# Local attention of every batch by row-tiled 64x64 score blocks, with V laid out block-diagonally by head pairs

## The chip, the cores and the metric

The kernel runs on one core of one Trainium2 chip, in one launch. The metric is the device time of that core in microseconds. The core has a tensor engine (TensorE, "PE" in the profile; "PEld" is its weight load, which overlaps it), a vector engine ("DVE"), a scalar engine (ScalarE, "ACT"), GpSimd ("POOL") and a sync engine ("SP"), which issues the transfers. Each runs its own list of instructions, and they meet at semaphores. TensorE reads the on-chip memory and writes accumulation banks, eight in number; the vector and scalar engines read those banks.

## The reference

For each of 4 batches there are 128 query tokens of 512 features and 2048 context tokens. All is fp32.

```python
x = x + attention(layernorm(x), ctx, ctx)          # 16 heads of 32, 2048 keys
x = x + local_attention(layernorm(x))              # 16 heads of 32
x = x + top1_expert_ffn(layernorm(x))              # 8 experts, 1024 hidden units
# local attention: tokens 0..63 see keys 0..63, tokens 64..127 see keys 64..127;
# its output [heads, tokens, 32] is then read as [128, 512] without going back to token order
```

So the local scores of a head are two 64x64 blocks on the diagonal of a 128x128 square; the other two blocks are not used. The change is about this second line only.

## The kernel before

**Cross attention.** A batch is 16 steps t of 128 context tokens (T = 16), two of them per block of 256 tokens (BLK = 8). In a step TensorE computes `scores(n, t)` for all 16 heads (line 1014: four heads at a time in four groups of 32 rows of the array, each group k to its own bank `ps_s[k]`), then projects either K (even t, `project_k`, line 986) or V (odd t, `project_v`, line 1000) of a later context block, in three passes over split high and low parts, then weighs the V of the step before (`weigh`, line 1028, four heads side by side in groups of 32 columns of the array). The vector engine takes the maxima of the scores (line 608), ScalarE the exps with their sums (line 466, 16 of 128x128), the vector engine the reciprocals, GpSimd scales V by them (line 383). `scores(t + 1)` overwrite the four banks `ps_s`, so they wait until the exps of step t have read them (`exp_done`, line 1010). ScalarE and GpSimd also split the context (lines 476 and 374), at even t behind the exps.

**The loop.** Batch 0 runs with no local work beside it. Batches 1 to 3 are a loop over n on each engine (line 1107 on TensorE), with steps t = -3 to 12: the last three steps of batch n - 1 and the first thirteen of batch n. Into it the rest of batch n - 1 is woven by hand: `local(n - 1, place)` is called at place 2t behind the scores and at place 2t + 1 behind `weigh`, on TensorE and the vector engine alike, and what stands at which place is a table (lines 237 and 239). After the loop come steps 13 to 15 of batch 3, and `local_last(3)`, which has nothing to weave into.

**The local work in the loop.** All of it goes through one bank, `ps_m`. Place 2: output projection (line 1041), residual and norm. Place 3: transposes of the normed rows (1047). Places 4 and 5: Q and K, transposed (1058); the vector engine adds the biases, K four times into `kd` (line 648), a block-diagonal tile that holds four heads' keys side by side with zeros between. Place 6: V (1064), bias added by the vector engine (654). Places 7 to 10: the scores of four heads by one 128-row matmul with `kd` (1073), all 128x128 per head; the vector engine copies the two diagonal blocks of each to `s2` (658, 659) and at places 8 and 10 shifts eight heads by their maxima (666, 667). ScalarE's `local_exp` at step 5 writes the exps into `p_pad`, 128x128 per head with zeros off the diagonal. Place 13: sums and reciprocals (675, 677). Places 14 to 21: for each four heads, four transposes of `p_pad` (1084), a copy to `p_t` (683), four matmuls with V, which give features by tokens (1091), a copy to `attn_t` (687). Place 22: four transposes back (1098) and the scaling by the reciprocals into `o2` (693). SP then writes `o2` to memory and reads it back as `mixed` (`local_heads`, lines 256 to 263, called at b = 6 of its loop over context blocks; a `load_ctx` waits for `v_done` of the block before). Place 24: residual and second norm, with GpSimd's power instruction (366). Place 25: transposes of the normed rows (1047), which ScalarE copies behind its last exps (`take_x2`, 493), and the logits of the router (1103).

**The last batch.** `local_last` computes the local scores another way: 32 matmuls of a 32-row group each, which give the 64x64 blocks alone, into the banks `ps_s`, free by then (line 1160); the vector engine reads maxima and shifts straight from them (719, 720), ScalarE takes exps of 64 columns per head (516), and one transpose serves two heads (1173). V (line 1166) is copied by ScalarE (518) and, with its halves swapped, by the vector engine (731, 732), so that 64 matmuls of 64 rows can weigh both halves (1191); the vector engine scales from two banks (742) and adds the V bias to the residual (746). Then come the heads' transfer, the norm, the routing and eight experts of fp32 matmuls (lines 1222 and 1233).

## Time and profile before

| what | us |
|---|---|
| median of 3 runs (lowest, highest) | 859.07 (856.74, 859.36) |
| the profiled execution: its own time | 859.77 |
| its span | 858.1 |
| TensorE busy | 769.5 (90%) |
| vector engine busy | 415.3 (48%) |
| ScalarE busy | 408.9 (48%) |
| GpSimd busy | 175.8 (20%) |

The span is what the profile sees between first and last instruction; the execution's own time is 1.7 us longer. Busy times overlap across engines and are averages over stages: the attention part lasts to about 643 us of the span, the last batch's local work and the routing to about 705, the experts to 842. The mean granted clock of TensorE is 0.947 of full speed. A matmul in fp32 appears as two MATMUL records. A row of the timeline has the start in us, the duration in us, the engine, the line, the operation, output<-inputs, rows*columns of the array in use, shape of the moving operand and the count of merged instructions; a bracket tells how long the engine stood idle before and what ended it. Matmuls are pipelined, so a group's duration overlaps what follows, and the distance between two starts is the better measure.

### The profile page before, as it was taken

To read this page: it belongs to the slowest core of one execution; us is meant where nothing else is said; L and a number is where in the kernel's file an instruction comes from. 1 tells how busy PE (TensorE), PEld (TensorE's weight loads), DVE (VectorE), ACT (ScalarE), POOL (GpSimd) and SP (SyncE) were. 2 spreads that over 40 slices of the span, in tenths; PEclk is the share of its full clock that TensorE was granted. 3 is DMA by queue.
4 is the path that set the end of the run, shared out by engine and by line. 5 is a ranking of instruction groups with operands and counts; after the bars stand their busy time and mean duration, and the time that the engine had idled before them with its cause. 6 is when DMAs were issued, how large, how long until landed. Compare 5 with 4: busy or idle time off the path is not lost.

```text
span 858.1 us, 20759 instructions
## 1 busy us (share of the span) xinstructions
PE 769.5 (90%) x8012; PEld 636.4 (74%) x8012; DVE 415.3 (48%) x826; ACT 408.9 (48%) x2103; POOL 175.8 (20%) x141
## 2 busy tenths in 40 slices
PE   4999999999999999999998999999947429999992
PEld 4888988887789788878886886888835328677760
DVE  5455545553675546458563554865522622222221
ACT  1565767764577668357764862776650100000000
POOL 5122234221122223022322221222210010000002
PEclk9999999999999999999998999999956759999996
DMA  8153200100010200000020000000109229999603
GB/s 295 63 223 106 103 26 27 52 25 2 25 52 26 52 27 26 25 26 26 26 75 26 29 26 25 27 26 27 26 1 358 84 93 353 346 342 349 219 13 110
DMA packets 40159, 81.34 MB, mean 95 GB/s; under 512 B 12544, under 2 KB 12544, under 8 KB 40064
## 3 DMA queue, kind: packets, MB, share of 16 engines
q1 hardware_dynamic: 38464, 74.78, 25.2%
q0 software_dynamic: 1600, 5.24, 1.7%
q8 instruction: 65, 1.06, 0.5%
q14 instruction: 30, 0.25, 0.1%
HBM read 70.84 MB, written 9.18 MB: 93 GB/s over the span
## 4 chain that ended last, share of the span: by engine, by line
PE 84%; DVE 5%; ACT 4%; DMA 3%; issue 2%; POOL 1%; POOLq 0%; SPq 0%; DVEq 0%; ACTq 0%
PE ps_proj L986 21%; PE ps_proj L1000 19%; PE ps_s L1014 8%; PE ps_s L1222 8%; PE ps_pv L1233 7%; PE ps_pv L1028 7%; PE ps_m L1058 4%; ACT e_sb L466 4%; PE ps_m L1041 2%; PE ps_m L962 2%; PE ps_m L1064 1%; PE ps_m L1073 1%; DVE kd L648 1%; DVE z L675 1%; DMA ctx_raw<-in_ctx_t 1%
## 5 line engine op out<-in xcount | busy, mean ns | idle before, releaser
L466 ACT ACTIVATE e_sb<-ps_s,nmax 128x128 f32<-128x128 f32 x1024 | 359.2, 405 | 208.5 <-DVE nmax L608 208.5
L466 ACT ACTIVATION_READ_ACCUMULATOR e_sb<-ps_s,nmax 128x1 f32 x1024 | 250.0, 244 | 0.0
L608 DVE TENSOR_REDUCE nmax<-ps_s 128x4 f32<-128x512 f32 x256 | 159.1, 685 | 64.9 <-PE ps_s L1014 64.7
L383 POOL TENSOR_TENSOR v_scaled<-v_raw,rz 128x512 f32<-128x512 f32 x64 | 68.0, 1063 | 468.2 <-DVE rz L613 314.4
L986 PE MATMUL ps_proj<-ctx_hi,wk_hi 128*128 128x256 f32 x512 | 149.5, 292 | 4.7 <-POOL ctx_lo L374 4.7
L986 PE MATMUL ps_proj<-ctx_lo,wk_hi 128*128 128x256 f32 x512 | 145.4, 284 | 0.0
L986 PE MATMUL ps_proj<-ctx_hi,wk_lo 128*128 128x256 f32 x512 | 145.4, 284 | 0.0
L1000 PE MATMUL ps_proj<-wv_hi,ctx_hi 128*128 128x512 f32 x256 | 107.2, 419 | 0.0
L986 PEld LDWEIGHTS ps_proj<-ctx_hi,wk_hi 128*128 128x128 f32 x512 | 98.8, 193 | 7.9 <-POOL ctx_lo L374 5.1
L1000 PE MATMUL ps_proj<-wv_hi,ctx_lo 128*128 128x512 f32 x256 | 100.8, 394 | 0.0
L1000 PE MATMUL ps_proj<-wv_lo,ctx_hi 128*128 128x512 f32 x256 | 100.7, 393 | 0.0
L986 PEld LDWEIGHTS ps_proj<-ctx_lo,wk_hi 128*128 128x128 f32 x512 | 98.8, 193 | 0.7 <-issue 0.7
L986 PEld LDWEIGHTS ps_proj<-ctx_hi,wk_lo 128*128 128x128 f32 x512 | 98.8, 193 | 0.0
L1014 PE MATMUL ps_s<-q_now,kt 32*128 32x128 f32 x2048 | 77.8, 290 | 9.0 <-issue 6.0
L1014 PEld LDWEIGHTS ps_s<-q_now,kt 32*128 32x128 f32 x2048 | 65.6, 192 | 24.8 <-issue 21.7
L1028 PE MATMUL ps_pv<-e_sb,v_scaled 128*32 128x128 f32 x2048 | 71.7, 282 | 10.2 <-POOL v_scaled L383 10.2
L374 POOL TENSOR_TENSOR ctx_lo<-ctx_raw,ctx_hi 128x1024 fp32r<-128x1024 f32 x32 | 77.6, 2425 | 6.3 <-ACT ctx_hi L476 6.3
L593 DVE TENSOR_TENSOR kt<-ps_proj,bk_col 128x512 f32<-128x512 f32 x64 | 44.0, 691 | 70.8 <-PE ps_proj L986 70.3
L602 DVE TENSOR_TENSOR v_raw<-ps_proj,bv_row 128x512 f32<-128x512 f32 x64 | 43.7, 690 | 62.2 <-PE ps_proj L1000 61.0
L1028 PEld LDWEIGHTS ps_pv<-e_sb,v_scaled 128*32 128x32 f32 x2048 | 54.1, 112 | 26.0 <-issue 13.5
L1222 PEld LDWEIGHTS ps_s<-xs_t,w 128*128 128x128 f32 x576 | 67.7, 197 | 6.4 <-issue 5.2
L1222 PE MATMUL ps_s<-xs_t,w 128*128 128x128 f32 x576 | 68.1, 281 | 2.4 <-DVE xs_t L899 2.4
(156 smaller groups left out, 732.6 us busy)
## 6 DMA issues: line engine op xcount, KB each, us to landing
w<-in_w SPq DMA_DIRECT2D x18, 2048.0 KB, 9.1
ctx_raw<-in_ctx_t SPq DMA_DIRECT2D x32, 512.0 KB, 3.3
wqkv<-in_wqkv_t SPq DMA_DIRECT2D x1, 3072.0 KB, 14.8
slots_x<-s SPq DMA_DIRECT2D x11, 256.0 KB, 4.3
b<-in_b SPq DMA_DIRECT2D x9, 256.0 KB, 11.8
xs<-slots_x SPq DMA_DIRECT2D x9, 256.0 KB, 8.7
slots_y<-y POOLq DMA_DIRECT2D x9, 256.0 KB, 6.9
wkv_raw<-in_wk SPq DMA_DIRECT2D x1, 1024.0 KB, 5.8
```

Source lines behind the costliest of these rows:

```text
L374: nc.gpsimd.tensor_tensor(out=ctx_lo[:, b % 2, :], in0=ctx_raw[:, b % 2, :], in1=ctx_hi[:, b % 2, :].bitcast(F32), op=ALU.subtract).then_i ...
L383: nc.gpsimd.tensor_tensor(out=v_scaled[:, t % 2, :].rearrange("p (h d) -> p h d", d=DH), in0=v_raw[:, t % 4, :].rearrange("p (h d) -> p h ...
L466: last = nc.scalar.activation(e_sb[:, t % 2, h * L:(h + 1) * L], ps_s[k][:, g, :], ACT.Exp, bias=nmax[:, t % 2, h:h + 1], scale=1.0, accum ...
L593: nc.vector.tensor_tensor(kt[:, b % 2, 2 * i:2 * i + 2, :], ps_proj[i][:, :].rearrange("p (m s) -> p m s", m=2), bk_col[:, 2 * i:2 * i + 2 ...
L602: nc.vector.tensor_tensor(v_raw[:, t % 4, :], ps_proj[t % 2][:, :], bv_row[:, :], ALU.add).then_inc(v_ready, 1)
L608: nc.vector.tensor_reduce(nmax[:, t % 2, :].rearrange("p (g k) -> p k g", k=G)[:, k, :], ps_s[k][:, :, :], AX, ALU.max, negate=True).then_ ...
L986: last = mm(ps_proj[i][:, m * SB:(m + 1) * SB], w[:, c, cols], z[:, b % 2, rows], start=k == 0, stop=k == 3 * C - 1, skip_group_check=True)
L1000: last = mm(ps_proj[i][:, :], z[:, b % 2, rows], w[:, c, :], start=k == 0, stop=k == 3 * C - 1)
L1014: last = mm(ps_s[k][:, g, :], kt[r, b % 2, g, rows], q_now[r, g, :], start=True, stop=True, skip_group_check=True)
L1028: last = mm(ps_pv[DH * k:DH * (k + 1), g, :], v_scaled[:, t % 2, h * DH:(h + 1) * DH], e_sb[:, t % 2, h * L:(h + 1) * L], start=t == 0 and ...
L1222: last = mm(ps_s[2 * (s % 2) + half][:, j, :], w1_sb[s][:, c, cols], xs_t[:, c, :], start=c == 0, stop=c == C - 1, skip_group_check=True)
L1233: last = mm(ps_pv[:, :, :].rearrange("p g l -> p (g l)"), h_t[:, j, :], w2_sb[s][:, j, :], start=j == 0, stop=j == J - 1)
```

## The change

All batches use the scores of `local_last`. `local_scores` stands at place 7, behind `weigh` of step 3, in the four banks of the cross scores; it waits until the exps of step 3 have been read, and the cross scores of step 4 wait for `s2_ready`, that is until the vector engine has read the local blocks. `local_v` follows it at once. V is stored block-diagonally by head pairs (`v2d`): for tokens 0 to 63 (index 0) and 64 to 127 (index 1), rows 0 to 63 hold the even head in the left 32 columns and rows 64 to 127 the odd head in the right 32. ScalarE writes one half and the vector engine the other, two copies each, without a bias. The P tile `p2` has 64 columns per head, one transpose serves two heads (places 9 and 10), and `weigh_local` (place 11) multiplies the transposed P as the stationary operand (128 rows, 64 columns) with `v2d` (64 moving columns), which gives tokens by features at once: no transposes back. The V bias is added to the residual (`bv2_mixed`). The scaling stands at place 12, the second norm at 16, its transposes at 17, the logits at 19; the sums are taken at place 10. `local_heads` of SP moves from b = 6 to b = 4, GpSimd's power instruction to step 7. The last batch uses the same functions, with the banks `ps_proj` for the transposes. The tiles `kd`, `p_pad`, `v2`, `p_t`, the row `bv2_row` with its transfer, and GpSimd's zeroing of `kd` and `p_pad` go; `v2d` is zeroed once.

```diff
-        p_pad = place("p_pad", [P, H, L], F32)
-        kd = place("kd", [P, G, G * L], F32)
+        p2 = place("p2", [P, H, HALF], F32)
+        p2t = place("p2t", [P, 2, G, L], F32)
+        k2t = place("k2t", [P, G, L], F32)
...
-        v2 = place("v2", [P, D], F32)
+        v2d = place("v2d", [P, 2, H // 2, 2 * DH], F32)
         s2 = place("s2", [P, H, HALF], F32)
-        p_t = place("p_t", [P, G, L], F32)
...
-        AT_WO, AT_X1, AT_Q, AT_K, AT_V, AT_S, AT_P, AT_O, AT_X2, AT_LG = 2, 3, 4, 5, 6, 7, 14, 22, 25, 25
-        AT_SUM, AT_X2_IN = 13, 24
+        AT_WO, AT_X1, AT_Q, AT_K, AT_S, AT_P, AT_PV, AT_X2, AT_LG = 2, 3, 4, 5, 7, 9, 11, 17, 19
+        AT_O, AT_X2_IN = 12, 16
...
                 for b in range(BLK - 1):
-                    if b == BLK - 2:
+                    if b == BLK // 2:
                         local_heads(n - 1)
                     if b + 2 < BLK:
                         load_ctx(n, b + 2)
...
-                        pool.wait_ge(q_done, NB)
-                        nc.gpsimd.memset(p_pad[:, :, :], 0.0).then_inc(p_zeroed, 1)
             split_low(0, 0)
             nc.gpsimd.memset(s2[:, :, :], 0.0).then_inc(zeroed, 1)
-            nc.gpsimd.memset(kd[:, :, :], 0.0).then_inc(kd_zeroed, 1)
+            nc.gpsimd.memset(v2d[:, :, :, :], 0.0).then_inc(v2_zeroed, 1)
...
             def local_exp(n):
-                act.wait_ge(p_zeroed, 1)
...
-                    last.then_inc(p2_exp, 1)
+                for k in range(G):
+                    act.wait_ge(s2_ready, G * n + k + 1)
+                    nc.scalar.activation(p2[:, k::G, :], s2[:, k::G, :], ACT.Exp, scale=SCALE).then_inc(p2_exp, 1)
+            def take_v2_low(n):
+                act.wait_ge(v2_zeroed, 1)
+                act.wait_ge(qkv2_done, 3 * n + 3)
+                for b in range(2):
+                    nc.scalar.activation(v2d[HALF * b:HALF * (b + 1), 0, :, DH * b:DH * (b + 1)],
+                                         v2_heads[0:HALF, :, b, :], ACT.Copy).then_inc(v2_ready, 1)
             def take_x2(n):
...
+                    if first < 0 and t == AT_X2 // 2:
+                        take_x2(n - 1)
                     if t % 2 == 0 and t // 2 + 2 < BLK:
                         split_high(n, t // 2 + 2)
-                    if first < 0 and t == AT_SUM // 2 - 1:
+                    if first < 0 and t == AT_S // 2:
                         local_exp(n - 1)
-                if first < 0:
-                    take_x2(n - 1)
+                        take_v2_low(n - 1)
...
-            for k in range(G):
...
-            nc.scalar.activation(v2[:, :], ps_m[:, :], ACT.Copy).then_inc(last_v_ready, 1)
+            local_exp(NB - 1)
+            take_v2_low(NB - 1)
             take_x2(NB - 1)
...
+            def take_v2_high(n):
+                dve.wait_ge(v2_zeroed, 1)
+                dve.wait_ge(qkv2_done, 3 * n + 3)
+                for b in range(2):
+                    nc.vector.tensor_copy(v2d[HALF * b:HALF * (b + 1), 1, :, DH * b:DH * (b + 1)],
+                                          v2_heads[HALF:P, :, b, :]).then_inc(v2_ready, 1)
...
                 if place == AT_K:
                     dve.wait_ge(qkv2_done, 3 * n + 2)
-                    dve.wait_ge(kd_zeroed, 1)
+                    nc.vector.tensor_tensor(k2t[:, :, :], ps_m4, bqk_col[:, C:2 * C].unsqueeze(2).to_broadcast([P, C, L]),
+                                            ALU.add).then_inc(qkv2_ready, 1)
+                if place == AT_S:
+                    dve.wait_ge(s2_done, n + 1)
                     for k in range(G):
-                        r = slice(DH * k, DH * (k + 1))
...
-                    link(last)
+                        block = ps_s[k][:, :, 0:HALF]
+                        link(nc.vector.tensor_reduce(nm2[:, k::G], block, AX, ALU.max, negate=True))
+                        nc.vector.tensor_tensor(s2[:, k::G, :], block,
+                                                nm2[:, k::G].unsqueeze(2).to_broadcast([P, G, HALF]), ALU.add
+                                                ).then_inc(s2_ready, 1)
+                if place == AT_S and not last:
+                    take_v2_high(n)
+                if AT_P <= place < AT_P + 2:
+                    i = place - AT_P
+                    if last and i == 1:
+                        take_v2_high(n)
+                    dve.wait_ge(pt_done, 2 * n + i + 1)
+                    nc.vector.tensor_copy(p2t[:, i, :, :], (ps_proj[i] if last else ps_m)[:, :].rearrange(
+                        "p (g l) -> p g l", g=G)).then_inc(pt_ready, 1)
+                if place == AT_PV - 1:
+                    dve.wait_ge(p2_exp, G * n + G)
+                    link(nc.vector.tensor_reduce(z2[:, :], p2[:, :, :], AX, ALU.add))
                     link(nc.vector.reciprocal(rz2[:, :], z2[:, :]))
-                if AT_P <= place < AT_P + 2 * G:
...
-                        nc.vector.tensor_copy(attn_t[:, g, :], ps_m4[:, 0, :]).then_inc(ot_ready, 1)
                 if place == AT_O:
-                    dve.wait_ge(ot_done, n + 1)
+                    dve.wait_ge(o2_done, n + 1)
                     wait(dve, heads_out, n * 16)
                                             ps_m[:, :].rearrange("p (h d) -> p h d", d=DH),
                                             rz2[:, :].unsqueeze(2).to_broadcast([P, H, DH]), ALU.mult
                                             ).then_inc(o2_read, 1)
+                    link(nc.vector.tensor_tensor(row, row, bv2_mixed[:, :], ALU.add))
                 if place == AT_X2_IN:
...
             def local_last(n):
-                for place in (AT_WO, AT_X1, AT_Q):
-                    local(n, place)
...
+                for place in (AT_WO, AT_X1, AT_Q, AT_K, AT_S, AT_P, AT_P + 1, AT_O):
+                    local(n, place, last=True)
                 route_first()
                 for place in (AT_X2_IN, AT_LG):
...
+                if t == AT_S // 2 + 1:
+                    wait(pe, s2_ready, n * G)
...
+            def local_scores(n, exps_read):
+                pe.wait_ge(qkv2_ready, 2 * n + 2)
+                pe.wait_ge(exp_done, exps_read)
+                for g in range(G):
+                    for a in range(2):
+                        some = slice(HALF * a, HALF * (a + 1))
+                        for k in range(G):
+                            r = slice(DH * k, DH * (k + 1))
+                            last = mm(ps_s[k][some, g, 0:HALF], q2t[r, g, some], k2t[r, g, some], start=True,
+                                      stop=True, skip_group_check=True)
+                last.then_inc(s2_done, 1)
+            def local_v(n, some):
+                pe.wait_ge(qkv2_ready, 2 * n + 2)
+                for c in some:
+                    last = mm(ps_m[:, :], xn_t[:, c, :], wqkv[:, c, 2 * D:3 * D], start=c == 0, stop=c == C - 1)
+                if C - 1 in some:
+                    last.then_inc(qkv2_done, 1)
+            def transpose_p(n, i, bank):
+                pe.wait_ge(p2_exp, G * n + 2 * i + 2)
+                for g in range(G):
+                    h = G * g + 2 * i
+                    last = nc.tensor.transpose(bank[:, g * L:(g + 1) * L],
+                                               p2[:, h:h + 2, :].rearrange("p b j -> p (b j)"), ident[:, :])
+                last.then_inc(pt_done, 1)
+            def weigh_local(n):
+                pe.wait_ge(v2_ready, 4 * n + 4)
+                for i in range(2):
+                    pe.wait_ge(pt_ready, 2 * n + i + 1)
+                    for g in range(G):
+                        q = 2 * g + i
+                        for a in range(2):
+                            some = slice(HALF * a, HALF * (a + 1))
+                            last = mm(ps_m[some, 2 * DH * q:2 * DH * (q + 1)], p2t[:, i, g, some], v2d[:, a, q, :],
+                                      start=True, stop=True, skip_group_check=True)
+                last.then_inc(o2_done, 1)
             def local(n, place):
...
-                if place == AT_V:
...
-                        last.then_inc(pt_done, 1)
+                if place == AT_S:
+                    local_scores(n, (n + 1) * T * G + (AT_S // 2 + 1) * G)
+                    local_v(n, range(C))
+                if AT_P <= place < AT_P + 2:
+                    i = place - AT_P
+                    if i == 0:
+                        pe.wait_ge(v2_ready, 4 * n + 4)
                     else:
-                        pe.wait_ge(pt_ready, n * G + g + 1)
...
-                    last.then_inc(ot_done, 1)
+                        pe.wait_ge(pt_ready, 2 * n + 1)
+                    transpose_p(n, i, ps_m)
+                if place == AT_PV:
+                    pe.wait_ge(pt_ready, 2 * n + 2)
+                    weigh_local(n)
                 if place == AT_LG:
...
+                local_scores(n, NB * T * G)
+                local_v(n, range(0, 2))
+                transpose_p(n, 0, ps_proj[0])
+                local_v(n, range(2, C))
+                transpose_p(n, 1, ps_proj[1])
+                weigh_local(n)
                 route_first()
-                for place in (AT_LG,):
+                for place in (AT_X2, AT_LG):
```

## Rows read from the trace of the kernel before

**Rows 1.** The page's chain that ended last, by engine

```profile
PE 84%; DVE 5%; ACT 4%; DMA 3%; issue 2%; POOL 1%; POOLq 0%; SPq 0%; DVEq 0%; ACTq 0%
```

**Rows 2.** Waits of TensorE: who waited, for whom, us in total, times, longest

```profile
PE ps_s L1014 <- issue: 6.0, 2, 3.0
...
PE ps_m L1103 <- ACT xn_t L493: 2.7, 4, 0.7
```

**Rows 3.** Timeline of TensorE, two steps without local work, by `weigh`

```profile
469.26 1.08 PE L1028 MATMUL ps_pv<-e_sb,v_scaled 128*32 128x128 f32 x32
...
477.33 1.08 PE L1028 MATMUL ps_pv<-e_sb,v_scaled 128*32 128x128 f32 x32
...
478.34 1.17 PE L1014 MATMUL ps_s<-q_now,kt 32*128 32x128 f32 x32
...
485.10 1.08 PE L1028 MATMUL ps_pv<-e_sb,v_scaled 128*32 128x128 f32 x32
```

**Rows 4.** Timeline of TensorE, steps 3, 4 and 5 of the second iteration

```profile
357.65 1.08 PE L1028 MATMUL ps_pv<-e_sb,v_scaled 128*32 128x128 f32 x32
...
362.43 1.17 PE L1014 MATMUL ps_s<-q_now,kt 32*128 32x128 f32 x32
...
365.38 3.70 PE L1064 MATMUL ps_m<-wqkv,xn_t 128*128 128x512 f32 x8 [1.78 <-DVE kd L648]
...
374.50 1.08 PE L1028 MATMUL ps_pv<-e_sb,v_scaled 128*32 128x128 f32 x32
...
394.16 1.08 PE L1028 MATMUL ps_pv<-e_sb,v_scaled 128*32 128x128 f32 x32
```

**Rows 5.** Timeline of TensorE, from the end of step 6 to the end of step 11

```profile
402.22 1.08 PE L1028 MATMUL ps_pv<-e_sb,v_scaled 128*32 128x128 f32 x32
...
404.34 0.66 PE L1084 MATMUL ps_m<-ident,p_pad 128*128 128x128 f32 x4
...
404.75 0.48 PE L1000 MATMUL ps_proj<-wv_hi,ctx_hi 128*128 128x512 f32 x1
...
445.09 1.08 PE L1028 MATMUL ps_pv<-e_sb,v_scaled 128*32 128x128 f32 x32
```

**Rows 6.** Timeline, last batch: local scores, first V matmuls, fourth shift, weighing

```profile
667.36 0.91 PE L1160 MATMUL ps_s<-k2t,q2t 32*64 32x64 f32 x64 [0.78 <-DVE k2t L713]
...
668.20 1.98 PE L1166 MATMUL ps_m<-wqkv,xn_t 128*128 128x512 f32 x4
...
671.15 0.43 DVE L720 TENSOR_TENSOR s<-ps_s,nm 128x256 f32<-128x256 f32 x1
...
674.99 0.24 PE L1191 MATMUL ps_s<-v,pt_last 64*64 64x32 f32 x1 [1.69 <-DVE v_swapped L732]
```

**Rows 7.** Timeline of ScalarE, step 6: first exp, and the split behind the last

```profile
397.14 0.37 ACT L466 ACTIVATE e_sb<-ps_s,nmax 128x128 f32<-128x128 f32 x1 [0.53 <-DVE nmax L608]
...
402.64 1.14 ACT L476 ACTIVATE ctx_hi<-ctx_raw 128x1024 fp32r<-128x1024 f32 x1
```

**Rows 8.** Chain that ended last, last batch: start us, us, what

```profile
671.14 1.72 PE ps_m L1166 x4
...
673.34 0.69 DVE pt_last L725
...
674.52 0.42 DVE v_swapped L732
...
676.51 0.77 DVE o L742 x2
...
677.29 3.00 DMA local_heads<-o
```

**Rows 9.** Timeline of TensorE, first iteration's V, and behind the loop's second return

```profile
206.03 5.40 PE L1064 MATMUL ps_m<-wqkv,xn_t 128*128 128x512 f32 x8 [1.77 <-DVE kd L648]
...
459.56 2.09 PE L1014 MATMUL ps_s<-q_now,kt 32*128 32x128 f32 x32 [2.99 <-issue]
```

**Rows 10.** Windows: stretch, length, busy by engine, granted clock, DMA share, GB/s

```profile
461.00:464.00 3.00, 3.00 (x20) 2.29 (x15) 2.29 (x4) 1.56 (x9) 0.00 (x0) 0.50 0.00 0
```

174 lines of the change are left out of this document (11 added, 163 removed).

## The prediction, made before the changed kernel ran

> **What bounds the kernel now.** The chain that ended last comes first: TensorE holds 84% of it [rows 1], so the question for each edit is what it takes from or adds to TensorE's own line of work. The view of waits then shows how little TensorE stands still inside the attention loop: two returns of the loop at 3.0 us each, four waits of 0.69 us ahead of the logits [rows 2], and in each of three iterations one of 1.78 for the vector engine's four block-diagonal K writes [rows 4]. Everything else there is instruction after instruction. The third view is TensorE's timeline, read from one `weigh` to the next: that is one step t of the loop. A step with nothing local in it takes 8.07 us when it projects K and 7.77 us when it projects V [rows 3], and the `weigh` itself 1.01 of it (477.33 to the scores at 478.34). What a step takes beyond that is the price of its local work, waits included, and these differences are my prices.
>
> **What goes, in each of the three loop iterations.**
> Step 3, from weigh at 357.65 to 374.50, takes 16.85 us [rows 4]; less 7.77 that is 9.08, of which the K projection of place 5 is 3.77, from 358.66, where the `weigh` of 1.01 ends, to the scores at 362.43 [rows 4] (it stays). The other 5.31 are the wait of 1.78 for `kd` and the V projection. Steps 4 and 5, 374.50 to 394.16, take 19.66 [rows 4] against 8.07 + 7.77 = 15.84: four full-array score matmuls, 3.82. Steps 7 to 11, 402.22 to 445.09, take 42.87 [rows 5] against 3 x 7.77 + 2 x 8.07 = 39.45: 16 transposes, 16 weighing matmuls, 4 transposes back and one stall of 0.47, together 3.42. The wait of 0.69 ahead of the logits goes as well: `take_x2` of ScalarE then runs at step 8 and the logits follow a whole step later. Sum of what goes: 5.31 + 3.82 + 3.42 + 0.69 = 13.24 us.
>
> **What comes, in each iteration.**
> Place 7: the last batch already runs this very list of 64 matmul instructions. From its first to the V matmul behind it is 0.84 us, and the vector engine ends the fourth shift at 671.58, 4.22 us after the start [rows 6]. Meanwhile TensorE projects V, which the loop now pays at 5.31 - 1.78 = 3.5; 0.84 + 3.5 = 4.3. Both ends meet, so the new wait of the cross scores on `s2_ready` costs about nothing: its cover is the V projection, and without that cover it would be 3.4. I take 4.3 (ends 4.2 and 5.2, the latter if the vector engine comes a V eviction of 0.7 late).
> Places 9 and 10: four transposes each. Four cost 0.41, from 404.34 to 404.75 [rows 5]; 0.82 for both.
> Place 11: 16 matmuls of 128 rows, 64 columns, 64 moving, as 32 instructions, no row shows these. A half of the array for 64 elements is as much array time as a quarter for 128, and such a list of 32 is the cross `weigh`: 1.08 [rows 3]. Below it could be 0.5 (64 small instructions in 0.84, [rows 6]); above, 32 at the full-array rate of 0.10 each would be 3.3 [rows 5]. I take 1.0, by the nearest row.
> Sum of what comes: 4.3 + 0.8 + 1.0 = 6.1. Net 13.24 - 6.1 = 7.14 us per iteration, 21.4 for three.
>
> **A rule against it.** The last batch's list of 64 starts goes through in 0.84 us, 13 ns apiece [rows 6]. The Trainium skill (TensorE: Matmul & The Clock Gate, "Wait — 56ns, not 53.3ns?") says that matmuls never start closer than about 25 ns, however small. By it the 64 would take 1.6, so 0.8 more per iteration and 2.3 less gain in all; the row decides, and I stay with 0.84.
>
> **Why the other engines don't stop it.** Borrowing the score banks asks that the step's exps be read. In a clean K step ScalarE's exps begin at 397.14 and the split behind them at 402.64 [rows 7]; with 1.01 for `weigh`, that step's scores started at 395.17 and the next at 403.23 [rows 4, 5]. The exps are read 0.6 before TensorE comes for the banks (0.3 in a V step, which is that much shorter); local scores stand where those scores stood. Queued behind the local waits on ScalarE are four short exps and two V copies, each about as long as the vector engine's half copy of 0.42 [rows 8]; the last exp ends some 0.5 and the copies 1.3 us after the cross scores start, before those give ScalarE anything (2.0, 395.17 to 397.14). On the vector engine two V copies follow the shifts, 0.85 us while the cross scores take 1.1. It also loses work: one `k2t` write for four of `kd`, no eight copies. The bias add of 0.68 that moves into the loop is in step 6, with no one waiting. On SP the two transfers of heads move from b = 6 to b = 4, ahead of one context load; that load waits for V of step 7, while the first transfer starts in step 6 and takes 3.00 [rows 8], so it isn't held. The return is needed at step 8, some 16 us on. POOL's power instruction is moved with it and stays behind the same v scaling. The dropped bias row transfer and the smaller zeroing lie in the first 30 us, behind weights: nothing.
>
> **Behind the loop.** The last batch replaces ScalarE's V copy plus two swaps of the vector engine by four half copies on both. The vector engine's part now starts when V is done, about 672.8, instead of behind ScalarE's copy and the second P copy at 674.03: two half copies 0.9, P copy 0.7, sum and reciprocal 1.57 (674.94 to 676.51), one scaling of 0.65 instead of two in 0.77; it ends near 676.6 against 677.28 [rows 8]: 0.7 on the path. TensorE's weighing lies under the sum of 1.23. Routing, experts and gathers shift as a whole.
>
> **The clock.** In the first iteration the V projection behind the 1.77 us wait took 5.40 instead of 3.70 [rows 4, 9]: the lower of the clock's two levels, 1.2 GHz, was granted for part of it. The wait goes, so 1.7 more. The two returns of the loop also leave 3.0 us of idling, after which TensorE ran at the lower level, 0.50 granted between 461 and 464 [rows 10]. They stay; I leave their price as it is. In all 21.4 + 1.7 + 0.7 = 23.8 us. The profiled execution took 859.77 (span 858.1), 0.7 above the median of 859.07; 859.77 - 23.8 = 836.0, and on the median **835.3 us**.
>
> **The rivals.**
> Forecast: chance 0.62, own range 832 to 840 (place 7 up to 0.9 each, place 11 half a us either way, a clock spell here or there).
> (a) *Packing doesn't hold between shapes*: place 11 runs at the full-array rate, 3.3 instead of 1.0, and each of three additional changes of tile shape per iteration lets the pipeline empty (one small matmul, 0.24 [rows 6]): 3 x (2.3 + 0.7) = 9.0, time 844.3. Against it: 32x64 tiles pass into the full-array V in [rows 6] without a gap. Chance 0.12. The Trainium skill (TensorEngine Tiling (Array Packing), "Key Properties") says that changing the tiling mode drains the engine; the passage at 668.20 shows none worth pricing.
> (b) *A wait takes the place of the old one*: cross scores wait 1.7 us per iteration for shifts held up by V evictions, and the clock falls behind each as it did once, 1.7: 3 x 3.4 = 10.2, time 845.5. For it: the two lines of place 7 meet within 0.1. Chance 0.12.
> (c) *The loop's returns get cheaper*: before each stand a 0.69 wait and the weak logits matmuls, which are now a `weigh`. From the scores behind the second return to the next weigh it is 9.70 us [rows 3, 9], against 7.77 - 1.01 = 6.76 in a clean step. If no clock spell follows, these 2.9 are won, and no more at the first return: 829.5 to 832.4. Chance 0.10.
> (d) *Slower*: the local chain of the last batch, first score matmul to scaled heads, is 9.9 us [rows 6, 8], of which TensorE works 6.1. Should the borrowed banks lay the whole chain bare in each iteration, that is 3.8, and with a clock loss of 2.9 behind it and at the loop's return (there, on top of what is paid now) 9.6 per iteration, 29 in all: 864. It decides from 23.8 / 3 = 7.9 us per iteration. Against it: places 9 to 11 come after a K step or more of other work. Chance 0.02; the same mechanism by half, within 0.3% (about 2.6 us, what a measurement of this kernel tells from no change), 0.02.
>
> **Numbers.** Faster 0.96, same 0.02, slower 0.02. The range takes in (c) and most of (a) and (b): 830 to 846.
>
> **What would show it.** Right: no wait ahead of the local V projection, steps 7 and 8 of an iteration at 7.8 and 8.1 between weighs but for the X2 transposes, place 7 at 4.3 from its first score matmul to the cross scores, place 11 near 1.0, logits without a wait, loop returns still 3.0. Wrong: TensorE waiting for `s` over 0.5 us, ScalarE's exps of step 4 as a releaser, place 11 over 2, or a lower granted clock behind place 7.

## The result and the profile after

In alternating runs on one chip the kernel after took 836.93 us (median of 4, 834.95 to 837.73) and the kernel before 857.9 (median of 4, 856.66 to 859.36): ratio 0.9752, 95% interval 0.9724 to 0.9779. The forecast was 835.3, range 830 to 846. The profiled execution took 837.58 us (span 835.9) against 859.77 (858.1), so 22.2 us have to be found in the traces. Between the medians the gain is 21.0: the profiled execution of the kernel before lay 1.9 above its median, that of the kernel after 0.7.

The page of the profile after, the chain that ended last, to be read beside [rows 1]:

```profile
PE 89%; DMA 3%; DVE 3%; issue 2%; ACT 2%; POOL 1%; POOLq 0%; SPq 0%; DVEq 0%; ACTq 0%
```

TensorE's share of the chain rose from 84% to 89%; the vector engine's fell from 5% to 3% and ScalarE's from 4% to 2%. The wait for `kd` is gone, and so are three of the four waits for ScalarE ahead of the logits. The view of waits of TensorE, beside [rows 2] (line, what it waited for: us in total, times, longest):

```profile
PE ps_s L957 <- issue: 6.4, 2, 3.4
...
PE ps_s L957 <- ACT e_sb L450: 1.4, 2, 0.7
...
PE ps_m L1062 <- ACT xn_t L479: 0.7, 1, 0.7
```

The 0.7 that is left of L1062 is the last batch's. The row of L957 for ACT is two waits of 0.7, and no wait on the local shifts stands in the view. Now the local work of one iteration in TensorE's timeline, beside [rows 4, 5]:

```profile
210.66 1.08 PE L971 MATMUL ps_pv<-e_sb,v_scaled 128*32 128x128 f32 x32
211.67 0.91 PE L985 MATMUL ps_s<-k2t,q2t 32*64 32x64 f32 x64
212.52 3.70 PE L992 MATMUL ps_m<-wqkv,xn_t 128*128 128x512 f32 x8
216.15 1.17 PE L957 MATMUL ps_s<-q_now,kt 32*128 32x128 f32 x32
...
224.21 0.66 PE L1000 MATMUL ps_m<-ident,p 128*128 128x128 f32 x4
224.80 1.17 PE L957 MATMUL ps_s<-q_now,kt 32*128 32x128 f32 x32
225.90 0.66 PE L1000 MATMUL ps_m<-ident,p 128*128 128x128 f32 x4
226.31 0.48 PE L940 MATMUL ps_proj<-wv_hi,ctx_hi 128*128 128x512 f32 x1
...
232.95 1.15 PE L1013 MATMUL ps_m<-v2d,p2t 128*64 128x64 f32 x32
234.03 1.17 PE L957 MATMUL ps_s<-q_now,kt 32*128 32x128 f32 x32
```

No row carries a bracket: TensorE doesn't stop. Starts subtracted: local scores 0.85 and V 3.63, so place 7 costs 4.48 (216.15 - 211.67); the transposes 0.59 at place 9 and 0.41 at place 10. `weigh_local` at place 11 costs 1.08, from 232.95 to the cross scores at 234.03. The cover at place 7 is as thin as the prediction had it. The vector engine's timeline, last shift and first V copy:

```profile
215.46 0.42 DVE L645 TENSOR_TENSOR s<-ps_s,nm 128x256 f32<-128x256 f32 x1
216.25 0.89 DVE L614 COPY v2d<-ps_m 64x256 f32<-64x256 f32 x2 [0.37 <-PE ps_m L992]
```

The last shift ends at 215.88 (215.46 + 0.42), and the cross scores that need its banks start at 216.15: 0.27 us to spare. The returns of the loop, beside [rows 9, 10], still stand:

```profile
294.28 2.09 PE L957 MATMUL ps_s<-q_now,kt 32*128 32x128 f32 x32 [3.00 <-issue]
```

```profile
446.86 1.75 PE L957 MATMUL ps_s<-q_now,kt 32*128 32x128 f32 x32 [3.42 <-issue]
```

**How iterations are compared.** From the start of one output projection to the next is one batch. Here are the two that bound the last one, before and then after:

```profile
495.31 3.70 PE L1041 MATMUL ps_m<-wo_sb,attn_t 128*128 128x512 f32 x8
...
644.34 6.61 PE L1041 MATMUL ps_m<-wo_sb,attn_t 128*128 128x512 f32 x8 [0.95 <-issue]
```

```profile
481.25 3.70 PE L1025 MATMUL ps_m<-wo_sb,attn_t 128*128 128x512 f32 x8
...
623.53 5.99 PE L1025 MATMUL ps_m<-wo_sb,attn_t 128*128 128x512 f32 x8 [0.95 <-issue]
```

Each of the first two such stretches holds one return of the loop. Behind a return the scores and the projection up to the next `weigh` take between 6.78 and 9.82 us in the profiles of this case, against 6.76 in a clean step, with 3.0 to 3.5 us of idle time before them; so I take the idle and the excess over 6.76 out and call the rest the *net stretch*. Before, it is 153.03 (the first also had 1.70 of clock loss behind the wait for `kd`) and 149.03 in the last, which holds no return; after, it is 146.30, 146.30 and 142.28. So an iteration is 6.73 to 6.75 us shorter. In the spans: 3 x 6.75 = 20.2, the first iteration's clock 1.7, the local chain of the last batch 0.54, the stretch of the last batch that lies ahead of that chain 0.92 (the same instructions, granted clock 0.74 instead of 0.72), less 0.80 for a first K projection that took 8.14 instead of 7.34 and less 0.3 at the returns (24.4 us of idle and of scores to `weigh` instead of 24.1): 22.2 to within 0.1.

### The profile page after: what moved, and what is told of

Same layout as the page of the kernel before. It is cut to its first block, busy times and chain, and to the rows that moved or that the text cites. A ratio compares the mean times of both kernels' runs of the same rounds, so it can differ in the third digit from the quotient of the medians.

```text
span 835.9 us, 20933 instructions
## 1 busy us (share of the span) xinstructions
PE 756.5 (91%) x8112; PEld 631.2 (76%) x8112; DVE 389.4 (47%) x789; ACT 409.0 (49%) x2110; POOL 173.1 (21%) x140
## 4 chain that ended last, share of the span: by engine, by line
PE 89%; DMA 3%; DVE 3%; issue 2%; ACT 2%; POOL 1%; POOLq 0%; SPq 0%; DVEq 0%; ACTq 0%
PE ps_proj L926 22%; PE ps_proj L940 22%; PE ps_s L957 9%; PE ps_s L1144 8%; PE ps_pv L971 8%; PE ps_pv L1155 7%; PE ps_m L1042 4%; PE ps_m L1025 2%; PE ps_m L902 2%; ACT e_sb L450 2%; PE ps_m L992 2%; DMA ctx_raw<-in_ctx_t 1%; PE ps_m L1031 1%; DMA yg<-slots_y,slot_i 1%; PE ps_m L1062 1%
## 5 line engine op out<-in xcount | busy, mean ns | idle before, releaser
L957 PE MATMUL ps_s<-q_now,kt 32*128 32x128 f32 x2048 | 77.5, 289 | 7.9 <-issue 6.4
L957 PEld LDWEIGHTS ps_s<-q_now,kt 32*128 32x128 f32 x2048 | 65.3, 191 | 21.4 <-issue 16.7
```

Source lines behind the costliest of these rows:

```text
L957: last = mm(ps_s[k][:, g, :], kt[r, b % 2, g, rows], q_now[r, g, :], start=True, stop=True, skip_group_check=True)
```

## Experiments

### 1. The shifts without their cover

```diff
                 if place == AT_S:
-                    local_scores(n, (n + 1) * T * G + (AT_S // 2 + 1) * G)
                     local_v(n, range(C))
+                    local_scores(n, (n + 1) * T * G + (AT_S // 2 + 1) * G)
```

> The changed kernel with the local V projection ahead of the local scores at place 7, so that nothing lies over the vector engine's read of the borrowed banks. Theory (the wait on s2_ready is real and is paid for by the V projection alone): TensorE waits some 3.2 to 3.4 us for the shifts in each of the three iterations, 10 us in all over the changed kernel, and since an idling of that length at the loop's return was followed by the lower clock, 1.5 to 3 us more each: 14 to 18 us slower than the changed kernel. Rival (the cross scores of step 4 would be held by the exps anyway, so the order doesn't matter): within 2 us of the changed kernel, no wait for s over 0.5.

Measured: 853.98 us (853.26 to 854.84), ratio to before 0.995 (0.9934 to 0.9966); its span is 852.2, 16.3 above that of after. Its view of waits, a stretch of the timeline and a window (columns: stretch, us, busy times, then the granted clock, DMA share and GB/s):

```profile
PE ps_s L957 <- DVE s L645: 10.1, 3, 3.4
```

```profile
211.42 3.70 PE L992 MATMUL ps_m<-wqkv,xn_t 128*128 128x512 f32 x8
215.05 0.91 PE L985 MATMUL ps_s<-k2t,q2t 32*64 32x64 f32 x64
219.31 2.09 PE L957 MATMUL ps_s<-q_now,kt 32*128 32x128 f32 x32 [3.35 <-DVE s L645]
```

```profile
220.00:225.00 5.00, 5.00 (x45) 4.78 (x42) 2.82 (x6) 3.18 (x18) 0.75 (x1) 0.51 0.01 3
```

The wait of the prediction's "without that cover it would be 3.4" is there, 3.35 us three times, 10.1 in all. Behind it TensorE runs at the lower of its two levels for a while (0.51 granted is 1.2 GHz); over the 10 us behind each of the three waits the mean granted clock is 0.72, 0.72 and 0.83. Scores and K projection take 9.53, 9.57 and 8.56 instead of 7.05, 6.5 us in all. So the order of two calls in place 7 is worth 17 of the 21 us between the medians. In this kernel each microsecond of waiting came with about 0.65 more in clock.

### 2. The weighing twice

```diff
-                for i in range(2):
+                for i in list(range(2)) * 2:
```

The list of `weigh_local` in the loop is issued a second time; the result is the same.

> The changed kernel with the 16 local weighing matmuls of place 11 issued twice in the loop (the second pass writes the same values). Theory (TensorE's own line sets the end, each of its microseconds counts): 1.0 to 1.1 us more in each of three iterations, span 3.1 us longer but for the clock at the loop's returns. Rival (0.3 to 0.6 us of slack behind the exps take added work in, or give removed work back): less than 1.5 us in all, or the next scores waiting for e_sb.

Measured: one run of 835.24, span 833.6. The net stretches are 147.22, 147.23 and 143.18: 0.90 to 0.93 more, a little under the 1.0 expected. The span is 2.3 *below* that of after all the same: behind the two returns scores to `weigh` took 8.35 and 6.78 instead of 9.62 and 8.34, the first K projection 7.24 instead of 8.14, and the last batch up to its local scores 20.88 instead of 22.10, each the same instructions. (Of the first K projection the profiles give no lower grant. Its matmuls start 0.21 us apart until 17.05 us in the kernel after and until 15.05 here, and 0.12 apart from there on, so a change of clock is likely and not shown.) A single total can't show 3 us here; net stretches can.

### 3. The norm as late as before

```diff
-        AT_WO, AT_X1, AT_Q, AT_K, AT_S, AT_P, AT_PV, AT_X2, AT_LG = 2, 3, 4, 5, 7, 9, 11, 17, 19
-        AT_O, AT_X2_IN = 12, 16
+        AT_WO, AT_X1, AT_Q, AT_K, AT_S, AT_P, AT_PV, AT_X2, AT_LG = 2, 3, 4, 5, 7, 9, 11, 25, 25
+        AT_O, AT_X2_IN = 12, 24
...
-                    if b == BLK // 2:
+                    if b == BLK - 2:
```

> The changed kernel with the second norm, its transposes and the logits back at places 24 and 25, the heads' transfers back at b = 6. Theory (the early places are worth only the wait of 0.69 ahead of the logits): 0.5 to 0.7 us more per iteration, 1.5 to 2.1 in all, and the transposes at place 25 take 0.41 to 0.66 before that wait. Rival (the places matter for the loop's return: the weak logits ahead of it bring the lower clock): the stretch from the scores behind each return to the next weigh is 1 to 3 us longer than the changed kernel's 9.62 and 8.34.

Measured: one run of 841.17, span 839.5. The waits are back:

```profile
PE ps_m L1062 <- ACT xn_t L479: 2.7, 4, 0.7
```

The net stretches are 147.03, 147.03 and 143.04, so 0.73 to 0.76 more each; 0.69 of it is the wait, as [rows 2] had it. That moving the second norm ahead is worth 0.7 an iteration holds. The span is 3.6 above that of after, of which this is 2.2. Scores to `weigh` behind the returns took 9.25 and 9.68 instead of 9.62 and 8.34: one shorter, one longer, and both inside the spread that kernels with early logits show, so the rival isn't borne out, and one run can't exclude a small effect.

### 4. The transposes at even places

```diff
-        ... AT_K, AT_S, AT_P, AT_PV, AT_X2, AT_LG = ... 5, 7, 9, 11, 17, 19
-        AT_O, AT_X2_IN = 12, 16
+        ... AT_K, AT_S, AT_P, AT_PV, AT_X2, AT_LG = ... 6, 7, 10, 13, 18, 20
+        AT_O, AT_X2_IN = 14, 16
```

The second set of transposes goes to AT_P + 2 instead of AT_P + 1.

> The changed kernel with K at place 6 instead of 5, the transposes of P at 10 and 12 instead of 9 and 10, the weighing at 13, the scaling at 14, the second transposes at 18, the logits at 20: full-array work stands between the cross scores and the projections, no longer between weigh and the row-tiled scores. Theory (going from a full-array list to the row-tiled scores costs 0.18 us, as four transposes take 0.59 ahead of the scores and 0.41 ahead of a projection): 0.18 less at each of three to four places per iteration, 1.6 to 2.2 us in all, ratio to the changed kernel 0.998. Rival (the 0.18 is only how pipelined ends are drawn, the sum of a step is the same): no difference between weighs when summed over an iteration. Second rival: the moved work delays V's evictions and a wait appears; slower.

Measured over five rounds: 834.28 us (832.14 to 836.67), ratio to before 0.9719 (0.97 to 0.9737); net stretches 145.60, 145.61 and 141.61, 0.67 to 0.70 less than after. Its interval overlaps that of after (0.9724 to 0.9779), so it is the stretches that show the gain. One place of it, where after has 0.59 at 224.21:

```profile
223.71 1.17 PE L957 MATMUL ps_s<-q_now,kt 32*128 32x128 f32 x32
224.82 0.66 PE L1000 MATMUL ps_m<-ident,p 128*128 128x128 f32 x4
225.23 0.48 PE L940 MATMUL ps_proj<-wv_hi,ctx_hi 128*128 128x512 f32 x1
```

At an even place full-array work stands between row-tiled scores and a full-array projection; at an odd one the row-tiled scores follow it, and that step costs 0.18 us more (0.59 against 0.41, with the same four transposes). The same step shows at the moved K (3.59 instead of 3.77) and at the second transposes (0.42 instead of 0.59); the logits gave 0.1. This is the term that the prediction set at nothing. Why the step costs it, no run tells.

### 5. Only the wait for kd taken from the kernel before

```diff
-        AT_WO, AT_X1, AT_Q, AT_K, AT_V, AT_S, AT_P, AT_O, AT_X2, AT_LG = 2, 3, 4, 5, 6, 7, 14, 22, 25, 25
+        AT_WO, AT_X1, AT_Q, AT_K, AT_V, AT_S, AT_P, AT_O, AT_X2, AT_LG = 2, 3, 4, 5, 12, 7, 14, 22, 25, 25
```

V waits for the last read of the scores' bank, the first scores for K, the first transposes of P for V.

> The kernel before with one edit: V's projection moves from place 6 to place 12, behind the four scores against kd (places 7 to 10), so that place 6 is empty and the scores at place 7 have a whole step more behind the eviction that builds kd. All the work stays; only the wait for kd (1.78 us an iteration) and what the clock loses behind it (1.7 us in the first iteration of the profile of before, nothing seen in the other two) can go. My theory prices the whole change at 22.2 us in the profiles, of which this wait is 5.3 and its clock 1.7: so this kernel should come out 5 to 7 us below before, near 852, with each stretch of L1041 to L1041, net of the loop's returns, 1.8 us shorter than 153.03 (the first 3.5 shorter). The rival, that most of the change's gain is this wait and its clock and that packing work into row-tiled blocks brings little, expects 12 us or more, below 847. A third outcome, the full 22 us, would make the packing idle. If the four scores at places 7 to 10 or the V at place 12 find a new wait, it is expected below 0.5 us each.

Measured over seven runs: 853.5 us (852.39 to 856.03), ratio 0.9955 (0.9938 to 0.9971), 4.5 below before, short of the 5 to 7 expected; its net stretches are 151.70, 151.68 and 147.65, 1.33 to 1.38 less (the first 3.0, with the 1.7 of clock that the profile of before had lost there). The wait of L1064 is gone. What it gives is less than its 1.78, since two new waits stand near it. Its timeline:

```profile
366.57 1.08 PE L1028 MATMUL ps_pv<-e_sb,v_scaled 128*32 128x128 f32 x32 [0.17 <-POOL v_scaled L383]
367.58 1.12 PE L1073 MATMUL ps_m<-kd,q2t 128*128 128x512 f32 x2
368.93 1.17 PE L1014 MATMUL ps_s<-q_now,kt 32*128 32x128 f32 x32 [0.23 <-ACT e_sb L466]
```

The scores that follow the wait-free `kd` matmul now catch up with ScalarE's exps and wait 0.23 (the step from 367.58 is 1.35 instead of 1.05), and the `weigh` just ahead of them waits 0.17 for V scaled by GpSimd (from the cross V projection to it 5.93 instead of 5.66). The local V itself costs what it did: the cross projection behind it is 0.3 longer, 6.24 instead of 5.95 here and 5.98 instead of 5.66 before. So a fifth of an iteration's 6.75 us is this wait, and the rival that most of the gain was the wait falls.

### 6. The four kd matmuls as dead work

```diff
+                if 13 <= place < 13 + G:
+                    g = place - 13
+                    pe.wait_ge(o2_read, n + 1)
+                    mm(ps_m[:, :], q2t[:, g, :], k2t[:, :, :].rearrange("p g l -> p (g l)"), start=True, stop=True)
```

> The kernel after with the four matmuls that the change removes put back as dead work: q2t of one group against all 512 columns of k2t, into ps_m, one at each of places 13 to 16, where ps_m is free and nobody reads the result; no eviction and no wait comes with them. The prediction charged the removed four at 3.82 us an iteration, apart from the wait for kd, from the step lines (1.05 and 0.56 for themselves, 0.29 on the K projection behind, twice). Theory: the net stretch of L1025 to L1025 goes from 146.30 to 150.1, 3.8 us more, whatever place they have. Rival: a part of the 3.82 came from where they stood (between the weighing and row-tiled scores) or from DVE's evictions of them; then it is 1.7 to 3 us, 0.42 being what one 128x512 by 128x128 matmul takes in a run of such. The last batch has none of it.

Measured: one run of 849.62, span 848.0; net stretches 150.12, 150.11 and 146.11, that is 3.81 to 3.83 more each. In the timeline (L1062 is here the dead matmul's line):

```profile
241.26 1.12 PE L1062 MATMUL ps_m<-k2t,q2t 128*128 128x512 f32 x2
242.31 1.17 PE L957 MATMUL ps_s<-q_now,kt 32*128 32x128 f32 x32
243.42 1.12 PE L1062 MATMUL ps_m<-k2t,q2t 128*128 128x512 f32 x2
243.98 0.79 PE L940 MATMUL ps_proj<-wv_hi,ctx_hi 128*128 128x512 f32 x1
```

1.05 in front of the scores and 0.56 in front of the projection, in the pattern of [rows 4] at other places. The removed 3.82 is TensorE's own time and not the vector engine's, and the largest term that goes for good is confirmed to 0.01 us. The other half of the rival stays open: two of the four again stand between `weigh` and row-tiled scores, where experiment 4 found 0.18 us each.

### 7. The local scores in another order

```diff
-                for g in range(G):
+                for k in range(G):
                     for a in range(2):
                         some = slice(HALF * a, HALF * (a + 1))
-                        for k in range(G):
+                        for g in range(G):
```

> The kernel after with the 64 small matmuls of the local scores in another order: the loop over the four row tiles outermost and the groups innermost, so that four in a row sit in the same 32-row by 64-column tile instead of going round the tiles. Same matmuls, same results. In the order of the change the 64 took 0.85 us; the eight tiles (four of rows, two of columns) had eight matmuls each, so one takes 0.85 / 8 = 0.11 us in its own tile. Theory: matmuls are let go in order, and one waits for its own tile to be free; 48 of the 64 then stand behind one of their own tile: 48 x 0.11 = 5.1 us at least and 64 x 0.11 = 6.8 at most, so the local scores take 5 to 7 us instead of 0.85 and each iteration, and the last batch, grows by 4.3 to 6. All of the 0.85 is then owed to the order. Rival: the array finds work for idle tiles further ahead in the queue, or small matmuls overlap within a tile; then the 64 stay below 2 us.

Measured: one run of 842.45, span 840.8; the list takes 2.62 us instead of 0.85, and the net stretches are 148.08 and, in the last, 144.06, 1.78 more.

```profile
210.95 2.69 PE L985 MATMUL ps_s<-k2t,q2t 32*64 32x64 f32 x64
213.57 3.70 PE L992 MATMUL ps_m<-wqkv,xn_t 128*128 128x512 f32 x8
```

Neither bound was met. The direction was right and the price wrong, for two reasons of my own making: 64 records are 32 matmuls (the prediction, too, speaks of 64 instructions), and 0.85 / 8 took each tile as busy all through the 0.85, which nothing showed.

### 8. A third order, to tell tile from row group

```diff
-                for g in range(G):
-                    for a in range(2):
-                        some = slice(HALF * a, HALF * (a + 1))
-                        for k in range(G):
+                for k in range(G):
+                    for g in range(G):
+                        for a in range(2):
+                            some = slice(HALF * a, HALF * (a + 1))
```

> The kernel after with the local scores in a third order: row tiles outermost as in the order before this one, but the two column tiles alternating inside it, so that no matmul stands behind one of its own 32x64 tile, while 28 of 32 still stand behind one of their own 32 rows. (A correction first: the 64 records of this list are 32 matmuls of the program, two records each, so the order of the change takes 0.85 / 32 = 27 ns a matmul, and the order with four in a row in one tile took 2.62, 82 ns a matmul.) Two explanations of that 2.62 are open. If a matmul waits for its own tile to be free, 24 of 32 waited there, some 0.10 us each, (2.62 - 8 x 0.027) / 24; here two tiles take turns and a pair takes 0.10, so the list takes 32 x 0.05 = 1.6 us. If matmuls of the same rows can't overlap, whatever their columns (the stationary operand of the next is loaded through the same rows), nothing is gained by the second column tile and the list takes 2.5 to 2.7 us, with a net stretch of 148.1 us from L1025 to L1025 as in that run. The Trainium skill (TensorE: Matmul & The Clock Gate, The mechanism) says that a weight load overlaps with running matmuls only where the row group differs, which speaks for the second.

Measured: one run of 839.32, span 837.6; last net stretch 142.92, 0.64 more than after.

```profile
210.59 1.56 PE L985 MATMUL ps_s<-k2t,q2t 32*64 32x64 f32 x64
212.09 3.70 PE L992 MATMUL ps_m<-wqkv,xn_t 128*128 128x512 f32 x8
```

1.50 us, near the 1.6 of the first explanation and far from the 2.5 of the second. So a matmul with 64 moving columns keeps its own 32x64 tile for about 0.10 us, the neighbouring column tile of the same rows runs beside it, and in the order of the change a tile is asked again only after eight starts of 27 ns on the average, 0.21 us, when it is free. That the order of the loops matters is shown; the 0.10 is an estimate from two totals. Single records of the trace of experiment 7 bear it out from another side: in one tile they mostly start 0.058 us apart, 0.12 for the two of a matmul, and here those of the two column tiles start in pairs 7 ns apart. By the rule of the Trainium skill quoted in the expectation (TensorE: Matmul & The Clock Gate, "The mechanism") 28 of the 32 would have kept their 82 ns; they take 47, so the trace does not agree with it for this list, though a smaller share of the rows in these 47 isn't excluded.

### 9. The loop written out

```diff
-            with pe.Fori(1, NB) as n:
+            for n in range(1, NB):
                 batch(n, FIRST)
```

The same on the other four engines.

> The kernel after with the loop over the batches written out on all five engines; no other edit. Theory: TensorE's idle of 3.0 to 3.4 us at each of the two returns of the loop is the jump itself, and the lower clock just behind it comes of that idle. Written out, both go: 2 x (3.0 to 3.4) of idle and 2 x (1.6 to 2.9) of clock, 9 to 12 us, so near 826.5, ratio to before 0.963. Rival: the stretch of code is fetched anew whether it is jumped to or run into, and idles of about 3 us turn up somewhere else in each batch; then the time stays within 3 us of 836.9. The net stretch from one WO projection to the next (146.30 us) should stay as it is by the theory, within 0.5 us.

Measured over three rounds: 827.26 us (825.7 to 828.11), ratio to before 0.9644 (0.9621 to 0.9666). Net stretches 146.61, 146.61 and 142.47, 0.2 to 0.3 more than after, since the `weigh` of some K steps takes 1.10 instead of 1.01. Where the two returns stood the timeline has no bracket, and at the first the clock stays at its upper level (window below; 1.00 granted is 2.4 GHz), where after has the second fence:

```profile
281.96 1.08 PE L971 MATMUL ps_pv<-e_sb,v_scaled 128*32 128x128 f32 x32
283.06 1.17 PE L957 MATMUL ps_s<-q_now,kt 32*128 32x128 f32 x32
```

```profile
283.00:289.00 6.00, 5.98 (x76) 5.85 (x73) 3.34 (x6) 3.92 (x23) 1.05 (x1) 1.00 0.29 90
```

```profile
294.00:297.00 3.00, 2.72 (x34) 2.41 (x35) 0.57 (x1) 0.72 (x1) 0.00 (x0) 0.50 0.04 8
297.00:304.00 7.00, 7.00 (x28) 5.37 (x30) 2.77 (x6) 5.71 (x32) 3.40 (x2) 0.75 0.00 0
```

The written-out kernel is 9.7 us below 836.93 (9.3 by the ratios to before, whose intervals lie apart); that is the price of the two returns, idle and clock together. The Trainium skill (Runtime: NRT & Kernel Launch, "Instruction fetch mechanics") says that a taken branch whose target is outside the prefetched pages stalls until it is fetched, while straight code is prefetched; the traces agree, with 3.0 to 3.5 us of idling at each return and none in its place when the code runs straight on. That it is the fetch that fills these 3 us, and not another part of the return, no row shows.

### 10. Written out, with even places

Both edits, 4 and 9, together.

> The written-out loop together with the transposes moved to the even places (the edit that took 0.70 us off each iteration). If the two are independent, the time is that of the written-out kernel less 3 x 0.70 = 2.1 us, near 824.4, ratio to before 0.961. Rival: part of that 2.1 us was the random share of the clock behind the returns, and with those gone the two kernels differ by under 1 us.

Measured over five rounds: 827.2 us (825.98 to 827.86), ratio 0.9633 (0.9614 to 0.9653): no better than the written-out kernel alone, where 2.1 us were expected. The 0.7 per iteration are there (stretches of 145.85, 145.84 and 141.77, together 2.2 less than in the kernel of 9). They are given back in the last batch, between the output projection and the local scores, 23.15 us against 20.86. Windows of its first part, here and then in the kernel of 9:

```profile
611.00:617.00 6.00, 5.67 (x7) 2.52 (x8) 0.23 (x1) 0.00 (x0) 0.00 (x0) 0.50 0.91 325
617.00:623.00 6.00, 2.15 (x6) 0.71 (x4) 2.94 (x7) 0.00 (x0) 0.55 (x1) 0.78 1.01 374
```

```profile
613.00:619.00 6.00, 5.42 (x8) 2.08 (x8) 0.45 (x2) 0.00 (x0) 0.00 (x0) 0.69 0.92 341
619.00:625.00 6.00, 2.51 (x14) 2.27 (x15) 2.57 (x7) 0.00 (x0) 0.55 (x1) 0.87 1.03 374
```

Granted clock 0.50 and 0.78 against 0.69 and 0.87, for the same instructions. The mean clock of the runs says the same, 0.953 to 0.955 in all five against 0.957 in all four. So the saving is real where it is made and, in the one profile of each kernel, is lost to the clock later; why the clock falls earlier in the one than in the other no run tells. The rival of the expectation named the right size and the wrong place.

### 11. The kernel before written out

The edit of 9 in the kernel before.

> The kernel before with the loop over the batches written out in the same way. It takes the returns of the loop, whose clock loss varies from profile to profile, out of the comparison. If the change is worth 6.7 us an iteration apart from the returns, the stretches of L1041 to L1041 here are 153.0 us long as they are with the loop net of returns, against 146.3 in the kernel after written out, and the two spans differ by 3 x 6.7 + 1.7 + 0.5 = 22.3 us at most and 20.6 at least. Rival: part of the gain came from the returns falling better in the kernel after; then the two written-out kernels differ by under 19 us.

Measured: one run of 847.69, span 846.0; stretches of 153.23, 153.29 and 149.44. The written-out pair differs by 846.0 - 824.1 = 21.9 us of span, so the change's gain doesn't come from returns that fall better. The stretches differ by 6.62, 6.68 and 6.97; the rest of the 21.9 is 0.6 ahead of the first and 1.1 in the last batch. So the total met its range, but not by the terms expected. The waits for `kd` are all here, and no clock is lost behind any, the first included:

```profile
207.11 3.70 PE L1064 MATMUL ps_m<-wqkv,xn_t 128*128 128x512 f32 x8 [1.77 <-DVE kd L648]
```

The 5.40 of [rows 9] is thus one of six such waits in the two profiles of the kernel before.

## Why the prediction was right

The mechanism was right: TensorE's own line of work got shorter and nothing else took its place. The forecast gain was 23.8; measured were 22.2 between the profiles and 21.0 between the medians. That the time missed by 1.6 us and not by 2.8 is luck: the kernel before came out at 857.9 beside the kernel after, and not at the 859.07 that the forecast started from. By the steps of the prediction:

- *What goes, 13.24 per iteration.* Borne out in its parts where they could be tried: the four scores 3.82 against 3.81 to 3.83 measured (experiment 6), the logits wait 0.69 against 0.73 to 0.76 (experiment 3), the wait for `kd` 1.78 in the trace, though on its own its removal gave 1.35 (experiment 5). The 3.42 for transposes, weighing and transposes back was not tried by itself.
- *What comes, 6.1.* The terms that were mis-sized: place 7 at 4.3 measured 4.48, places 9 and 10 at 0.82 measured 1.00, place 11 at 1.0 measured 1.08. Together 0.44, so 7.14 becomes 6.70, against the measured 6.75; over three iterations this is 1.2 of the 1.6 us between 23.8 and 22.2; the rest lies outside the loop. The 0.18 in the first two is in the main the same thing (the 4.3 was also rounded down from 0.84 + 3.53): the prediction priced places from rows that stood ahead of a projection, and V of place 7 and the transposes of place 9 stand ahead of row-tiled scores. The local K projection of 3.77 in [rows 4] had it already, since the same 32 matmuls for Q, which stand ahead of a cross projection, take 3.6. The timeline after still has that row:

```profile
189.58 3.84 PE L1042 MATMUL ps_m<-xn_t,wqkv 128*128 128x128 f32 x32
193.18 0.36 PE L926 MATMUL ps_proj<-ctx_hi,wk_hi 128*128 128x256 f32 x1
```

- *A rule against it.* The 0.84 taken from the row came in at 0.85. But the argument counted records: the list is 32 matmuls, 27 ns a matmul and 13 a record. Counted by matmul, the floor of about 25 ns of the Trainium skill (TensorE: Matmul & The Clock Gate, "Wait — 56ns, not 53.3ns?") gives an estimate of 32 x 25 ns = 0.8 us and no extra 0.8, so the sum was safe. The trace agrees with it on the list's average alone: at its start eight records, of at least four matmuls, begin within 0.05 us (window of L985, TensorE):

```profile
211.67:211.72 0.05, 0.05 (x8) 1.00 0.00 0
```

  The floor is therefore not what sets this list's pace; experiments 7 and 8 point to the tiles.
- *Why the other engines don't stop it.* Right: no wait ahead of local V or of the cross scores of step 4, with 0.27 to spare at the second, and steps without local work still at 7.77 and 8.07. The added vector work shows nowhere on TensorE's line.
- *Behind the loop.* 0.7 forecast, 0.54 measured (9.93 to 9.39 from first local score to scaled heads). The 0.15 that is missing lies ahead of the V copies: they start 5.61 us after the first local score, where the prediction had 672.8 - 667.36 = 5.44. The chain after, beside [rows 8]:

```profile
651.24 0.43 DVE v2d L614
...
652.16 0.69 DVE p2t L655
652.86 1.14 DVE z L659
...
654.30 0.70 DVE o L666
```

  The order is the predicted one: V copies, P copy, sum, one scaling, 3.76 us from the start of the first to the end of the last, against 0.9 + 0.7 + 1.57 + 0.65 = 3.82 forecast.
- *The clock.* Between the two profiles the 1.7 of the first iteration came back. That it belongs to the change isn't shown: the kernel before written out has the same three waits and loses no clock behind them (experiment 11), so this term hangs on which execution was profiled. The price of the returns was left as it is; it moved by 0.3.
- *The rivals.* (a) Packing holds between shapes, but not free of charge: "none worth pricing" was wrong by 0.18 us at each step from full-array work to row-tiled scores, two of which (V at place 7, the transposes at 9) the sum left unpriced; the rival had priced three at 0.24. Its larger part, place 11 at 3.3, is refuted by 1.08. The Trainium skill's rule of a drain when the tiling mode changes (TensorEngine Tiling (Array Packing), "Key Properties") agrees with the trace in this direction, with 0.18; that the 0.18 is a drain isn't shown, and the other direction shows no cost of its own. (b) The wait didn't come. It was 0.27 us away, and experiment 1 shows its price once bare: 16.3 us. (c) The returns stayed: 3.00 and 3.42 idle, and scores to `weigh` behind them still 9.62 and 8.34. What they would bring when removed is 9.7 us. (d) Nothing pointed that way.

## What to carry to other kernels

Price local work by the distance between the starts of its neighbours, in the trace of the kernel before, and take the row whose *successor* is the same kind of work: what follows set the price here by 0.18 us each time. When an engine must read what the next step overwrites, put independent work of at least that length between the two; here swapping two calls gave back 17 of 21 us, two fifths of it through the clock. Where small matmuls are packed into tiles, let consecutive ones go round all tiles, and compare kernels by stretches without the noisy places, since a single total hid 2.8 us of added work.

## What the hardware showed that was not expected

- Going from full-array matmuls to 32-row tiles costs about 0.18 us (four transposes 0.59 against 0.41, local K projection 3.77 against 3.60 for Q); between the row-tiled scores and a full-array list behind them no such cost stands out: from the cross scores to what follows it is 1.10, be it a projection or local transposes.
- A list of 32 matmuls in 32x64 tiles takes 0.85, 1.50 or 2.62 us by order alone.
- The same wait of 1.8 us for `kd` was followed by a lower clock once in six times (1.7 us lost), the wait of 3.35 us three times in three (1.5 to 2.5 us lost).
- The loss of clock behind the same 3.0 to 3.5 us of idling is between 0 and 3 us from one return to the next, and one saving of 2.2 us in the loop went with 2.3 us of lower clock in the last batch (experiment 10).
- A return of this loop costs TensorE 3.0 to 3.5 us of idling, in all ten profiles of kernels with the loop.
